# A recommender tower on one core: where GpSimd's gathers stand between its half products, and where the last filler matmuls stand

## What was changed

In each step the two gathers for a half of tile n + 2 go behind the half product of the same number, in place of all four behind half product 0. Each pair waits for the transposes of its own half of tile n, which leave the buffer. At the end, two filler calls (four matmuls in the profile) ahead of the last selection become one call behind it.

```diff
         @block.gpsimd
         def _(pool):
-            def gather(n):
-                wait(pool, transposed, halves_filled(n - NV))
-                for g in range(NT):
+            def gather(n, hs=(0, 1)):
+                wait(pool, transposed, NQ * (n - NV) + hs[-1] + 1)
+                for g in range(2 * hs[0], 2 * hs[-1] + 2):
                     pool.indirect_dma_start(
...
                     multiply(nc.gpsimd, pr, x, x, (8, 0, pool_rows(n))).then_inc(pool_products, 1)
-                    if q == 0 and n < NU - 2:
-                        gather(n + 2)
+                    if n < NU - 2:
+                        gather(n + 2, (q,))
...
             select(LAST, 1)
-            keep_busy(Y[:, 1, 0:P], 2)
             select(LAST, 2)
+            keep_busy(Y[:, 1, 0:P], 1)
             pe.wait_ge(h2_dve, HC2)
             outputs(LAST - 1)
```

## The program it belongs to

```python
e = stack([tbl_f[ids[:, f]] for f in range(16)], axis=1)      # 512 x 16 x 256, float32
xk = e
for i in range(3):
    z = einsum('bfe,bge->bfge', e, xk).reshape(B, 256, E)     # all products of feature pairs
    z = relu(einsum('bcl,oc->bol', swapaxes(z, 1, 2), Ws[i]) + bs[i])
    z = sum(z, axis=-1)                                       # 512 x 16
    outs.append(z)
    xk = broadcast_to(z[:, :, None], (B, 16, E))
h = concatenate([concatenate(outs, axis=1), dense_ctx], axis=1)   # 512 x 64
h = relu(h @ W_top1 + b_top1)                                 # 64 x 512
h = relu(h @ W_top2 + b_top2)                                 # 512 x 256
y = h @ W_top3                                                # 256 x 1
```

## Baseline

| | before |
|---|---|
| time, median of 3 runs | 165.57 us (165.53 to 165.82) |
| profiled execution: its own time / span in the trace | 165.72 us / 163.9 us |
| TensorE matmuls busy | 144.4 us (88%) |
| VectorE busy | 146.0 us (89%) |
| ScalarE busy | 123.3 us (75%) |
| GpSimd busy | 129.1 us (79%) |
| mean granted TensorE clock | 0.977 |
| 64 gathers on GpSimd, one | 61.7 us, 964 ns |
| 28 half products on GpSimd, one | 59.5 us, 2154 ns |

### One profiled run, no edit

How to read it: one execution, slowest core, us unless ns; L and a number is a source line. 1 busy time by engine, 2 the same in 40 slices (tenths; PEclk the granted TensorE clock), 3 DMA queues, 4 the chain that set the end, 5 groups by cost and what they waited for, 6 DMA issues and landing times.

```text
span 163.9 us, 6436 instructions
## 1 busy us (share of the span) xinstructions
PE 144.4 (88%) x2708; PEld 99.3 (61%) x2708; DVE 146.0 (89%) x145; ACT 123.3 (75%) x431; POOL 129.1 (79%) x101
## 2 busy tenths in 40 slices
PE   7955999999696969697999969979999989998993
PEld 7945478667363645465677644647767656547781
DVE  3369999999999999999999999699999999968921
ACT  3024163597979798989899884999998899898930
POOL 0777765797989898888979798988889799949700
PEclk9999599999999999999999995999999999999999
DMA  2343473312212131303031221313040310000000
GB/s 56 83 118 114 142 232 92 109 59 66 68 54 80 39 99 28 112 4 108 26 100 40 64 70 34 100 30 108 4 111 25 99 37 4 6 0 9 1 0 1
DMA packets 7846, 10.37 MB, mean 63 GB/s; under 512 B 4614, under 2 KB 5511, under 8 KB 7818
## 3 DMA queue, kind: packets, MB, share of 16 engines
q0 software_dynamic: 3072, 8.39, 17.6%
q1 hardware_dynamic: 4602, 1.58, 3.9%
q10 hardware_dynamic: 144, 0.00, 0.0%
HBM read 9.89 MB, written 0.08 MB: 61 GB/s over the span
## 4 chain that ended last, share of the span: by engine, by line
POOL 28%; PE 12%; issue 8%; ACT 8%; DVE 8%; DMA 2%; DVEq 0%; POOLq 0%
POOL PR L342 15%; POOL X L360 13%; DVE PR L342 5%; ACT prod L444 4%; PE Y L758 4%; ACT Y L432 3%; DMA X<-in_table,idx 2%; PE T L731 2%; PE T L804 1%; DVE prod L617 1%; PE T L908 1%; PE ZB L780 1%; PE Y L790 1%; ACT prod L453 1%; ACT XT L407 1%
## 5 line engine op out<-in xcount | busy, mean ns | idle before, releaser
L342 DVE TENSOR_TENSOR PR<-T,XT 128x1024 f32<-128x1024 f32 (+6 forms) x74 | 102.3, 1431 | 4.2 <-ACT XT L407 4.2
L360 POOL DMA_INDIRECT X<-in_table,idx x64 | 61.7, 964 | 21.1 <-issue 16.3
L758 PE MATMUL Y<-PR,w_sb 128*32 128x272 f32 x1024 | 69.0, 410 | 6.9 <-DVE PR L342 6.7
L342 POOL TENSOR_TENSOR PR<-XT 128x1024 f32<-128x1024 f32 (+2 forms) x28 | 59.5, 2154 | 2.2 <-ACT XT L407 2.0
L444 ACT ACTIVATE prod<-prod,bias_sb 128x256 f32<-128x256 f32 x116 | 57.3, 502 | 1.0 <-DVE prod L617 0.9
L758 PEld LDWEIGHTS Y<-PR,w_sb 128*32 128x32 f32 x1024 | 31.7, 113 | 29.8 <-DVE PR L342 7.5
L617 DVE TENSOR_TENSOR prod<-U,ZB 128x2048 f32<-128x2048 f32 (+2 forms) x18 | 33.9, 1893 | 1.4 <-PE ZB L780 1.4
L407 ACT ACTIVATE XT<-T 128x1024 f32<-128x1024 f32 (+1 forms) x18 | 16.7, 929 | 18.4 <-PE T L731 12.5
L432 ACT ACTIVATE Y<-Y,bias 128x136 f32<-128x136 f32 x64 | 21.6, 337 | 9.0 <-PE Y L764 8.7
L731 PE MATMUL T<-ident_sb,X 128*128 128x128 f32 x128 | 20.2, 294 | 5.5 <-DMA X<-in_table,idx 5.4
L444 ACT ACTIVATION_READ_ACCUMULATOR prod<-prod,bias_sb 128x1 f32 x116 | 22.6, 195 | 0.0
(11 more groups left out here) (79 smaller groups left out, 95.0 us busy)
## 6 DMA issues: line engine op xcount, KB each, us to landing
X<-in_table,idx POOLq DMA_INDIRECT x64, 3.4
w_sb<-in_w SPq DMA_DIRECT2D x1, 512.0 KB
w_sb<-in_w SPq DMA_DIRECT2D x1, 226.0 KB
H<-sums_rows SPq DMA_DIRECT2D x9, 8.0 KB, 1.6
sel_sb<-in_sel SPq DMA_DIRECT2D x1, 128.0 KB
w3row_sb<-in_w3row SPq DMA_DIRECT2D x1, 128.0 KB
sums_rows<-zz SPq DMA_DIRECT2D x7, 8.0 KB, 2.2
ident_sb<-in_ident SPq DMA_DIRECT2D x1, 64.0 KB, 2.3
```

What stands on the lines that cost most here:

```text
L342: return eng.tensor_tensor(pr, x0.broadcast_to(shape), x1.broadcast_to(shape), ALU.mult)
L360: pool.indirect_dma_start(out=X[:, n % NV, g, :], out_offset=None, in_=table, in_offset=bass.IndirectOffsetOnAxis(ap=idx[:, NT * n + g:NT ...
L758: pe.matmul(Y[TR * j:TR * j + TR, h, 0:YC], w0_sb[:, c, :], PR[:, n % NPB, h, c, CB * j:CB * (j + 1), :].rearrange("q b s -> q (b s)"), st ...
```

## Expected

With GpSimd, VectorE and TensorE nearly full mid-kernel, the last hand-over was taken to count: 165.6 + 1.6 (late gathered rows) - 0.3 (fewer fillers at the end) = 166.9 us, between 165.0 and 168.3 us.

## Measured

New time over old: 1.0075, so slower.

| | before | after |
|---|---|---|
| time, median of 11 runs each | 165.60 us (165.37 to 166.34) | 166.93 us (166.46 to 167.93) |
| ratio after / before | | 1.0075, 95% interval 1.0054 to 1.0095 |
| profiled execution: its own time / span | 165.72 / 163.9 us | 166.63 / 164.8 us |
| mean granted TensorE clock | 0.977 | 0.989 |
| VectorE busy | 146.0 us | 146.4 us |

The account below looks back on a forecast made before the run.

Parts of the forecast that it names:

- The late issue: GpSimd: second half of tile 11 issued about 2.2 us later, less 0.6 us gained over seven steps; rows about 1.6 us later.
- The long pause at tile 11: Around 98 us: TensorE idles about 3 us, slow contraction moves by as much, VectorE's pause grows from 1.5 to about 3.1 us.
- Later tiles are covered by the slip: Tiles after tile 11: they land late too, but behind a schedule that has slipped already, so no further cost.
- The sum of +1.6 us: Middle of the kernel: the moved gathers cost +1.6 us in all, taken from VectorE's longer pause.
- The end: -0.3 us: Before the second selection at the end: half of the 0.71 us of filler matmuls is gone, gaining 0.3 us.
- the two terms: The forecast's summands: +1.6 us for the gathers in the middle and -0.3 us for the fillers at the end.
- The way to the fast side that I named: GpSimd's work about 1 us earlier, late half absorbed in TensorE's idle time, no clock fall: 164.4 us; faster by over 0.2%: 0.2.

## Review

### Why the prediction was right in size, and where its steps missed

**The measured cause.** The changed kernel takes 1.3 us more (166.93 against 165.60 us) because on GpSimd a half product now stands ahead of the third and fourth gather of each tile, so that the rows of each tile's second half land later than TensorE wants them. From tile 10 on (of the 16 tiles of 32 samples; it is gathered in step 8) there is too little slack for this: the contraction behind the late rows ends later, and VectorE, which has the sums of it to spread, stood still for 2.28 us in all, against 1.47 and 1.51 us in two traces of the old order. TensorE itself waited 6.2 us for gathered rows, against 1.8 and 3.7 us, but these waits are a poor measure: 4.2 us of them came with no loss and 4.5 us with the whole. With the moved gathers alone the ratio was 1.0079 (1.0063 to 1.0094), with the changed end alone 0.9993. With the same alternation of two gathers and a half product, but the pair ahead of its half product (from step 3 on), it was 1.0002: neither the pairs nor the switches cost time that can be measured, only the half product ahead of the last pair.

**The late issue: right in size, by luck.** I had the fourth gather of tile 11 start about 1.6 us later: 2.2 us for the half product, less 0.6 us that GpSimd gains over seven steps. It started at 95.81 in place of 94.17 us, 1.64 us. The 2.2 us were near: against the first gather of its tile it started 2.35 us later than before. But the gain in each step, 0.1 us from GpSimd's gaps, was not there. A step takes 8.79 us in place of 8.81, because a half product alone takes 1.96 us and one of a back-to-back pair 1.93, and more first gathers of 0.99 us occur. What made up for it is that this trace's first gather behind a product started 0.54 us earlier (27.64 against 28.18 us), which isn't of the change: with the gathers moved alone the fourth gather of tile 11 started at 96.20, 2.0 us late.

**The long pause at tile 11: wrong.** I had the rows land 1.6 us later, TensorE idle for about 3 us, a slow contraction behind it and VectorE pause for 3.1 us. The transposes that wait for the rows started only 0.54 us later (98.59 against 98.05 us), 2.8 us behind the start of the gather and not 3.9 as in the trace that I read; TensorE idled 1.53 us, its clock stayed at 1.00, and VectorE paused 0.20 us. A slow landing and a fall of the clock of a single execution had been taken for fixed parts of the kernel. The fall came behind 98 us in one trace, behind 108 us in two others, and not at all in the middle of the five others, the changed kernel's among them. The Trainium skill, page "TensorE: Matmul & The Clock Gate", Part 1, says of the rise to the higher level under sustained matmuls that its point varies from run to run; here it is the later fall that varied.

**Later tiles are covered by the slip: wrong.** I had them land behind a schedule that has slipped already, at no further cost. But at tile 11 VectorE had not slipped: at 104.44 us it was 1.1 us ahead of the kernel before, whose trace has the slow contraction there, and 0.2 us behind the trace with only the end changed, which hasn't. It was the tiles behind that made it late: of VectorE's pauses 0.35 and 0.20 us go with tiles 10 and 11, and 0.62, 0.82 and 0.29 us with tiles 13, 14 and 15, together 2.28 us against the single 1.47 us before. When tile 15 alone was gathered in the old order, the ratio was still 1.0107: the kernel was late already. When the changed order stood in steps 2 to 7 only, it was 1.0007. So the loss builds up in the steps between, 8 to 12 (tiles 10 to 14).

**The sum of +1.6 us: 0.3 us too large.** Measured for the gathers alone: 1.3 us. The size was near, but its source wasn't the one pause that I added it up from. GpSimd runs without a pause over 0.31 us from 28 to beyond 130 us, and its pace doesn't depend on when TensorE gets its rows. So I read each late landing as the same lateness over again, and the end as later by about that lateness once. This is a reading that the numbers fit, and no run tests it by itself. The fourth gather of tile 14 started 1.1 us later with both parts of the change, 1.5 us with the gathers moved alone, 1.6 us with the gathers moved in all steps but the last, and 2.2 us earlier with each pair of gathers ahead of its half product in all steps; the times moved by +1.3, +1.3, +1.5 and -1.7 us. Where it moved by 0.3 us or less, the time didn't change measurably.

**The end: -0.3 us was not there.** I took one filler call (half of 0.71 us) as gained. From the start of the first selection to the hidden layer's first matmul it is 2.38 us before and 2.23 us after. From start to start, the fillers went from 0.64 to 0.42 us, but the two selections, now one behind the other, from 0.61 and 0.52 to 0.70 and 0.58 us, and the output matmuls behind them from 0.61 to 0.53 us. With the changed end alone the kernel measured 0.9993 (0.9984 to 1.0002), so at most 0.26 us. That the errors of the two terms cancelled to within 0.1 us of the time is luck.

**The way to the fast side that I named** wanted GpSimd to come forward by about 1 us and the late half to be absorbed. An earlier GpSimd is indeed worth time: with each pair of gathers ahead of its half product in all steps, two gathers fill 2.02 us in which GpSimd had waited for its first operand. The fourth gather of each later tile came some 2 us earlier, TensorE's waits fell to 0.4 us, VectorE no longer paused, and the kernel took 163.91 us (0.9896). So the kernel before was paying for late rows already, with its 1.5 us of pauses. With the same order from step 3 on, so that the 2.02 us stay empty, it was 1.0002. The change itself brought no such gain.

**Still open:** what made the rows of tile 11 late. From the start of their last gather to their landing it took 3.8, 2.8 and 4.0 us in the three traces in which that tile's four gathers follow one another, and 2.7 us in all three in which a half product parts them as in the changed kernel. So the old order may be slow there by itself; no run takes it apart.

### What to carry to other kernels

On an engine that both issues loads and computes and has no idle time, as GpSimd here, an instruction placed ahead of a load delays it by about its whole duration (a half product of 2.44 us by 2.35 us). Look up which transfer of a tile the consumer waits for last, and put the computation behind that one; then look for idle time of the same engine early in the kernel, into which loads can be pulled. Read a wait or a fall of the clock in a single trace as one draw, and check whether another trace of the same code has it in the same place before a sum is built on it.

### What the runs showed of the hardware

- A fall of TensorE's clock in the middle can leave the time as it is. Behind the idle time of 1.33 us ahead of 98.05 the granted clock was 0.61 over 98.0 to 102.4 us, between the levels 1.2 and 2.4 GHz, and a contraction took 3.44 us in place of 2.04; yet the profiled execution took 165.72 us, and one of the kernel with only the end changed, whose trace has no fall there, 165.91 us. The slow contraction seems to run in time that would have gone to waits for the next rows: 1.8 us of them in the first trace, 3.7 us in the second. This isn't so everywhere. The traces with a fall in the middle have a mean granted clock of 0.98, those without one 0.99. On one chip, 3 executions of the kernel before with 0.98 had a median of 165.62 us and 10 with 0.99 of 165.63 us; on another it was 166.06 us (5 executions) and 165.49 us (12). Where the clock fell in executions without a trace isn't on record.
- A wait of 1.3 to 1.7 us was followed by the lower clock in some cases and not in others: 1.62 us ahead of 107.76 (gathers moved alone) was, with a contraction of 3.73 us; 1.60 us ahead of 107.35 and 1.53 us ahead of 98.59 (the changed kernel) were not (2.04 us).
- A gather of 128 rows (128 KB) took GpSimd 0.95 us, 0.99 behind another kind of instruction, with 0.30 us between two gathers, 0.16 behind a product and 0.02 ahead of one. Between 60 and 150 us it took 2.7 to 4.2 us from its start to the landing of the rows. The Trainium skill, page "DMA: Bandwidth & Descriptors", "Anatomy of one DMA — SWDGE (gpsimd) path", gives about 2.0 us plus the bytes over 436 GB/s, an estimate of 2.3 us for one gather; the traces are 0.4 us and more above it.
